# Gated delta rule kernel: substitution coefficients and crossed gram blocks moved by small transfers through memory

### Which function is being tuned?

```python
qkv = _causal_dwconv_silu(x @ qkv_w.T, conv_w)
k = _l2norm(k); q = _l2norm(q) * DK ** (-0.5)
alpha = jnp.exp(jax.nn.log_sigmoid(x @ gk_w.T) / NORMALIZER)
beta = jax.nn.sigmoid(x @ b_w.T)
def step(Sstate, inp):
    q_t, k_t, v_t, a_t, b_t = inp
    Sstate = Sstate * a_t[..., None, None]
    v_pred = jnp.einsum('bhk,bhkv->bhv', k_t, Sstate)
    delta = (v_t - v_pred) * b_t[..., None]
    Sstate = Sstate + jnp.einsum('bhk,bhv->bhkv', k_t, delta)
    o_t = jnp.einsum('bhk,bhkv->bhv', q_t, Sstate)
    return (Sstate, o_t)
```

### What does the change do?

For steps 1 to 15 SyncE writes the eight diagonal blocks of the gram matrix to memory (`diag`), one transfer for each block, waits for all of them and reads them back broadcast to the 16 partitions of each block, again one transfer for each block. The betas are transposed once at the start, stored with 32 transfers, and read back negated for each step with eight transfers. VectorE then forms the squared norms and factors from the fetched rows (`key_factors`), ahead of the two products that finish q. Two transfers replace GpSimd's crossed copies. The product on TensorE, its copy on ScalarE, the masks and folds on VectorE and the spread on GpSimd are left in step 0 alone. GpSimd's masking of the decay rows moves ahead of its other work of the iteration.

```diff
                     load_rows(build)
+                    load_beta(build)
+                if build is not None:
+                    cross_gram(build)
...
+            def load_beta(step):
+
+                if step == 1:
+                    sp.wait_ge(beta_stored, 16 * NC * B * HKV)
+                else:
+                    nb_done.wait(sp, step - 1, 1)
+                for n in range(NB):
+                    own = slice(n * BLK, (n + 1) * BLK)
+                    rows = beta_rows[chunk(step), group(step), n].unsqueeze(0).broadcast_to([BLK, B, GRP * BLK])
+                    sp.dma_start(nbeta[own].rearrange("p b h t -> p b (h t)"), rows).then_inc(ld_nbeta, 16)
+
+            def cross_gram(step):
+
+
+                g = gram[step % 2]
+                gram_kept.wait(sp, step, 1)
+                if step:
+                    for n in range(NB):
+                        own = slice(n * BLK, (n + 1) * BLK)
+                        sp.dma_start(diag[step % 2, n].rearrange("b (t s) -> t b s", t=BLK), g[own, :, own]).then_inc(diag_stored, 16)
+                    sub_done.wait(sp, step - 1, 6)
+                    kk_chain.wait(sp, step - 1, 4)
+                    sp.wait_ge(diag_stored, 16 * NB * step)
+                    for n in range(NB):
+                        blocks = diag[step % 2, n].unsqueeze(0).broadcast_to([BLK, B, BLK * BLK])
+                        sp.dma_start(coef[n * BLK:(n + 1) * BLK, :, 0:BLK * BLK], blocks).then_inc(ld_coef, 16)
+                gh_ready.wait(sp, step - 2, 6)
+                sp.dma_start(gx[step % 2][sides[0]], g[sides[1], :, sides[1]]).then_inc(ld_gx, 16)
+                sp.dma_start(gx[step % 2][sides[1]], g[sides[0], :, sides[0]]).then_inc(ld_gx, 16)
...
+            sp.wait_ge(su["brow_kept"], 1)
+            for c in range(NC):
+                for b in range(B):
+                    for j in range(HKV):
+                        r0 = ((c * B + b) * HKV + j) * GRP
+                        sp.dma_start(beta_rows[c, j, :, b].rearrange("n (h t) -> h n t", h=GRP),
+                                     brow[r0:r0 + GRP].rearrange("p (n t) -> p n t", t=BLK)).then_inc(beta_stored, 16)
...
-                        gx_done.wait(pe, chain, 2)
+                        pe.wait_ge(ld_gx, 32 * (chain + 1))
...
-                if run and build is not None:
-                    for b in range(B):
-                        broadcast_rows(b)
...
+                pe.wait_ge(su["beta"], 1)
+                pe.transpose(bankY[0][:, P:2 * P], beta[:], ident).then_inc(su["brow"], 1)
...
-                    for b in range(B):
-                        keep_coef(build, b)
...
+                def key_factors():
+
+
+                    dve.wait_ge(ld_coef, 16 * NB * build)
+                    ts(kkr[:, 0], coef[:, :, 0:BLK * BLK:BLK + 1], EPS_K, None, ALU.add).then_inc(kk_chain.sem, 1)
+                    kk_chain.wait(dve, build, 1)
+                    nc.vector.reciprocal(kkr[:, 1], kkr[:, 0]).then_inc(kk_chain.sem, 1)
+                    tt(out=kkr[:, 2], in0=kkr[:, 0], in1=sel.unsqueeze(1).broadcast_to([P, B, BLK]), op=ALU.mult)\
+                        .then_inc(kk_chain.sem, 1)
+                    dve.wait_ge(ld_nbeta, 16 * NB * build)
+                    sub_done.wait(dve, build - 1, 6)
+                    kk_chain.wait(dve, build, 2)
+                    tt(out=coef[:, :, BLK * BLK:].rearrange("p b (h t) -> p b h t", h=GRP), in0=nbeta[:],
+                       in1=kkr[:, 1].unsqueeze(2).broadcast_to([P, B, GRP, BLK]), op=ALU.mult).then_inc(nb_done.sem, 1)
+                    kk_chain.wait(dve, build, 3)
+                    nc.vector.tensor_reduce(kk[:, 1], kkr[:, 2], AX.X, ALU.add).then_inc(kk_chain.sem, 1)
...
-                if build is not None:
+                if chain is None:
...
-                    if chain is None:
-                        dve.wait_ge(ld_cst, 16)
-                    for b in range(B):
-
-                        gram_kept.wait(dve, build, 1)
-                        tt(out=gbd[:, b], in0=G[:, b * P:(b + 1) * P], in1=blockdiag, op=ALU.mult).then_inc(gm_done.sem, 1)
...
                 if run and build is not None:
+                    key_factors()
                     silu(qT[bp_][:, 0:2], 2, 2, 2)
                     silu(qT[bp_][:, 2:4], 4, 2, 3)
...
-                def cross_gram():
-
-                    gram_kept.wait(pool, build, 1)
-                    gh_ready.wait(pool, build - 2, 6)
...
-                    nc.gpsimd.tensor_copy(gx[bp_][sides[0]], gram[bp_][sides[1], :, sides[1]]).then_inc(gx_done.sem, 1)
-                    gx_done.wait(pool, build, 1)
-                    nc.gpsimd.tensor_copy(gx[bp_][sides[1]], gram[bp_][sides[0], :, sides[0]]).then_inc(gx_done.sem, 1)
-                    gx_done.wait(pool, build, 2)
...
-                if build is not None:
-                    cross_gram()
-                    for b in range(B):
-
-                        gc_done.wait(pool, build, b + 1)
-                        spread_ready.wait(pool, (build - 1), b + 1)
+                if run and build is not None:
+                    mask_rows()
+                if chain is None:
+                    for b in range(B):
+
+                        pool.wait_ge(su["gc"], b + 1)
                         tt(out=spread[:, b, 0:BLK * BLK].rearrange("p (t s) -> p t s", t=BLK),
                            in0=gc[:, b].unsqueeze(1).broadcast_to([P, BLK, BLK]),
-                           in1=sel.unsqueeze(2).broadcast_to([P, BLK, BLK]), op=ALU.mult).then_inc(spread_done.sem, 1)
-                    bp_done.wait(pool, build, 1)
+                           in1=sel.unsqueeze(2).broadcast_to([P, BLK, BLK]), op=ALU.mult).then_inc(su["spread"], 1)
+                    nb_done.wait(pool, build, 1)
                     for b in range(B):
                         tt(out=spread[:, b, BLK * BLK:].rearrange("p (h t) -> p h t", h=GRP),
                            in0=bp[:, b].unsqueeze(2).broadcast_to([P, GRP, BLK]),
-                           in1=sel.unsqueeze(1).broadcast_to([P, GRP, BLK]), op=ALU.mult).then_inc(spread_done.sem, 1)
+                           in1=sel.unsqueeze(1).broadcast_to([P, GRP, BLK]), op=ALU.mult).then_inc(su["spread"], 1)
...
-                        coef_done.wait(pool, build, b + 1)
+                        if build == 0:
+                            pool.wait_ge(su["coef"], b + 1)
+                        else:
+                            nb_done.wait(pool, build, 1)
+                            pool.wait_ge(ld_coef, 16 * NB * build)
```

More of the change, by code:

```diff
@@ L178, in build_program @@
         crow = sb("crow", P)
+        brow = sb("brow", P)
+        nbeta = sb("nbeta", B, GRP, BLK)
+        kkr = sb("kkr", 3, B, BLK)
+        beta_rows = nc.dram_tensor("beta_rows", (NC, HKV, NB, B, GRP * BLK), F32, kind="Internal").ap()
+        diag = nc.dram_tensor("diag", (2, NB, B, BLK * BLK), F32, kind="Internal").ap()
         cum_rows = nc.dram_tensor("cum_rows", (NC, B, HKV, GRP * P), F32, kind="Internal").ap()
@@ L270, in build_program @@
             "gb", "z", "abs", "exp", "exp1", "ln", "lg0", "lg", "beta", "crow", "crow_kept", "ncum", "cum", "tab", "w", "pw", "one",
-            "x0", "wkv", "conv", "whi_kv", "wlo_kv")}
-        cum_stored = sem("cum_stored")
+            "x0", "wkv", "conv", "whi_kv", "wlo_kv", "gm", "gc", "kk0", "bp0", "spread", "rows", "coef", "brow", "brow_kept")}
+        cum_stored, beta_stored = sem("cum_stored"), sem("beta_stored")
+        diag_stored, ld_coef, ld_nbeta, ld_gx = (sem(n) for n in ("diag_stored", "ld_coef", "ld_nbeta", "ld_gx"))
         ld_rows = [sem("ld_rows0"), sem("ld_rows1")]
@@ L276, in build_program @@
             sig(n, 1) for n in ("w_hi_done", "w_lo_done", "wg_hi_done", "wg_lo_done"))
-        proj_ready, k_turned, v_turned, gram_ready, q_turned, spread_ready = (
-            sig("proj_ready", 6), sig("k_turned", 1, LAST_C), sig("v_turned", 1), sig("gram_ready", 1), sig("q_turned", 2),
-            sig("spread_ready", 2))
+        proj_ready, k_turned, v_turned, gram_ready, q_turned = (
+            sig("proj_ready", 6), sig("k_turned", 1, LAST_C), sig("v_turned", 1), sig("gram_ready", 1), sig("q_turned", 2))
         qk_ready, ks_ready, g_ready, h_turned = (
@@ L286, in build_program @@
             sig("y_ready", 1))
-        tap0_done, tanh_done, ktok_done, coef_done = (
-            sig("tap0_done", 6), sig("tanh_done", 3), sig("ktok_done", 1, LAST_C), sig("coef_done", 2))
+        tap0_done, tanh_done, ktok_done = sig("tap0_done", 6), sig("tanh_done", 3), sig("ktok_done", 1, LAST_C)
         qss_done, dexp_done, gtanh_done, hn_copied, ht_done = (
@@ L295, in build_program @@
         tap_sum, taps_done, silu_done = sig("tap_sum", 12), sig("taps_done", 6), sig("silu_done", 3)
-        gram_kept, gx_done = sig("gram_kept", 1), sig("gx_done", 2)
-        gm_done, gc_done, kk_chain, bp_done, v_done = (
```

(78 more changed lines are left out.)

### Where does the old version spend its time?

One profiled execution on the slowest core, in us unless ns is written; L12 is line 12 of the kernel. 1 busy time (PEld: TensorE's weight loads), 2 busy tenths in 40 slices (PEclk: granted clock), 3 DMA queues, 4 the chain that ended last, 5 costly groups with the idle time before them and its releaser, 6 DMA issues.

```text
span 652.4 us, 15567 instructions
## 1 busy us (share of the span) xinstructions
PE 595.6 (91%) x5073; PEld 490.3 (75%) x5073; DVE 551.9 (85%) x2056; ACT 442.6 (68%) x1510; POOL 322.7 (49%) x408
## 2 busy tenths in 40 slices
PE   6667899999989999999899999998999886999996
PEld 6555768776968787769687868696878663999995
DVE  2988989999999999999999999999999975555554
ACT  3434759796867697868676978686779695462331
POOL 2536282846472728374727293737272822143332
PEclk9668999999999999999999999999999997999999
DMA  7250100030111010201110101010000220000000
GB/s 241 101 98 5 62 1 34 2 82 1 35 34 35 32 33 3 80 4 33 34 47 20 34 3 34 1 34 9 26 8 29 92 103 0 2 1 2 17 18 33
DMA packets 11951, 23.85 MB, mean 37 GB/s; under 512 B 2144, under 2 KB 5600, under 8 KB 11488
## 3 DMA queue, kind: packets, MB, share of 16 engines
q1 hardware_dynamic: 11872, 22.87, 12.1%
HBM read 21.75 MB, written 1.11 MB: 35 GB/s over the span
## 4 chain that ended last, share of the span: by engine, by line
PE 67%; DVE 14%; issue 7%; ACT 7%; POOL 3%; DMA 0%; SPq 0%; POOLq 0%; DVEq 0%; ACTq 0%
PE bank L491 8%; PE bank L726 6%; PE bank L510 6%; PE bank L808 6%; PE bank L712 5%; PE bank L740 4%; DVE conv L1239 3%; PE bank L824 3%; PE bank L733 3%; ACT bank L997 2%; PE bank L621 2%; PE bank L689 2%; PE bank L702 2%; PE bank L592 2%; PE bank L612 2%
## 5 line engine op out<-in xcount | busy, mean ns | idle before, releaser
L1239 DVE SCALAR_TENSOR_TENSOR conv<-bank,w_conv,conv 128x256 f32<-128x256 f32 x288 | 128.7, 478 | 10.6 <-ACT conv L868 5.3
L1656 POOL TENSOR_TENSOR HF<-zsub,cst 128x256 f32<-128x256 f32 x32 | 22.5, 723 | 142.2 <-DVE zsub L1281 142.2
L1277 DVE TENSOR_TENSOR zprod<-sub,zsub 128x20 f32<-128x20 f32 (+15 forms) x512 | 81.2, 199 | 0.0
L1281 DVE TENSOR_REDUCE zsub<-zprod 128x4 f32<-128x20 f32 (+15 forms) x512 | 75.3, 188 | 0.0
L491 PE MATMUL bank<-xb_hi,w_hi 128*128 128x262 f32 x192 | 64.4, 336 | 6.2 <-ACT bank L997 4.6
L868 ACT ACTIVATE conv<-bank,w_conv 128x256 f32<-128x256 f32 x96 | 43.7, 469 | 29.0 <-PE bank L491 21.5
L510 PE MATMUL bank<-wo,OT 128*128 128x256 f32 x256 | 61.6, 385 | 0.0
L1552 POOL TENSOR_TENSOR rms<-ssum,pw 128x8 f32<-128x8 f32 x16 | 26.2, 1636 | 69.8 <-DVE ssum L1215 69.8
L491 PE MATMUL bank<-xb_lo,w_hi 128*128 128x262 f32 x192 | 56.4, 294 | 0.0
L491 PE MATMUL bank<-xb_hi,w_lo 128*128 128x262 f32 x192 | 56.0, 292 | 0.0
L1590 POOL TENSOR_TENSOR sub<-coef 128x256 f32<-128x256 f32 (+1 forms) x64 | 55.6, 888 | 0.0
(11 more groups left out here) (178 smaller groups left out, 1893.3 us busy)
## 6 DMA issues: line engine op xcount, KB each, us to landing
DT<-cum_rows SPq DMA_DIRECT2D x16, 512.0 KB, 4.9
w_raw<-wqkvT SPq DMA_DIRECT2D x3, 768.0 KB, 7.4
wg_raw<-wgT SPq DMA_DIRECT2D x4, 512.0 KB, 5.6
wo<-owT SPq DMA_DIRECT2D x4, 512.0 KB, 5.0
x_res<-xtok SPq DMA_DIRECT2D x2, 512.0 KB, 6.1
ff_all<-wgateT SPq DMA_DIRECT2D x1, 1024.0 KB, 4.7
ff_all<-wupT SPq DMA_DIRECT2D x1, 1024.0 KB, 8.3
ff_all<-wdownT SPq DMA_DIRECT2D x1, 1024.0 KB, 10.2
```

The source lines that it names most:

```text
L1239: stt(out=conv[:, m], in0=view[:, :, HALO - i:XW - i], scalar=w_conv[:, bj * TILES + m, TAPS - 1 - i:TAPS - i], in1=conv[:, m], op0=ALU.mu ...
L1277: tt(out=zprod[:, b, :, 0:t + 1], in0=sub[:, b, :, t, 0:t + 1], in1=zsub[:, b, :, 0:t + 1], op=ALU.mult).then_inc(z_prod.sem, 1)
L1281: nc.vector.tensor_reduce(zsub[:, b, :, t + 1], zprod[:, b, :, 0:t + 1], AX.X, ALU.add)\
```

### How fast was the old version?

| what | value |
|---|---|
| median of 3 runs (lowest to highest) | 656.79 us (655.52 to 657.9) |
| profiled execution: its time, its span | 654.17 us, 652.4 us |
| PE busy | 595.6 us (91%) |
| DVE busy | 551.9 us (85%) |
| ACT busy | 442.6 us (68%) |
| POOL busy | 322.7 us (49%) |
| chain that ended last, by engine | PE 67%, DVE 14%, issue 7%, ACT 7%, POOL 3% |
| from 75 to 540 us: DVE busy, PE busy, of 465.00 us | 435.13 us, 442.87 us |
| in the iteration shown below: product of the spread rows (PE, line 621), 4 matmul instructions | 1.34 us |
| the same: masks, folds and factors (DVE, lines 1303 to 1320 and 1335) | 2.1 us of busy time |
| the same: copy of the product (ACT, line 887) | 0.97 us |
| the same: crossed copies and spread (POOL, lines 1579 to 1620) | 2.3 us of busy time |

### Faster or slower?

New time over old: 1.126, so slower.

The changed kernel takes 738.83 us (median of 4 runs, 738.05 to 742.87), against 656.88 us before (now the median of 4 runs). The ratio is 1.126, with a 95% interval of 1.122 to 1.131: 82 us slower.

What follows compares the result with a forecast made beforehand. VectorE was taken to set the stretch where the change acts, with TensorE also nearly full. To 656.8 us it added about 51 us over 15 iterations and some 3 us for beta's stores: 711 us, range 680 to 742.

Steps and rivals of the forecast that it cites:

- The direction, and the place of the loss: VectorE's products for q: slower by over 0.3% with chance 0.91; what VectorE saves earlier goes into the wait.
- The length of the two rounds: SyncE's eight stores, then eight loads: 0.44 to 0.49 us per issue, landing 1.6 us after issue.
- That the number of transfers is what makes the rounds long: SyncE's two rounds of eight: each transfer issued in a row takes 0.44 to 0.49 us.
- The delay of the products for q: On VectorE, the products start near 322.7 us instead of 319.38 us, 3.3 to 3.5 us late.
- The step that was short: Everything behind the products for q on VectorE, and TensorE's join, slip with them; about 51 us over 15 iterations.
- The start and the end of the loop: The 32 stores of beta, 14 us of issuing, delay the first stores of blocks by some 3 us more.
- What the change removes on TensorE: 1.34 us of matmuls taken away on TensorE in each iteration, with no effect on the time in the sum.
- The fast way: Issue far below 0.44 us, both rounds within 7 us, VectorE keeps 1.1 us per iteration: about 641 us; faster, chance 0.06.

### Why was the prediction right, and where it was short?

The main cause of the loss is that VectorE, which runs in program order, has to wait for two rounds of eight small transfers each, the second round behind the landing of the first. It waits 46.6 us in 15 iterations for the last loads. With all the transfers kept but nobody waiting for them or using what they fetch, the kernel took 675.0 us, 1.036 times the kernel before, instead of 738.8 us, 1.126 times. The second cause is on TensorE: its granted clock falls to half behind its own wait for VectorE. With the wait for the transfers kept and TensorE filled with five matmuls in each iteration whose values nobody uses, the kernel took 710.8 us, 1.092 times before. With the wait for the transfers gone and TensorE filled as well it was 1.011 times, and that last 0.011 stays open.

- **The direction, and the place of the loss** were right. The prediction put it at VectorE's products for q, which can't start before the loads have landed, and said that what VectorE saves ahead of them goes into the wait. In the trace of after VectorE has 25 us less work (527.3 against 551.9) and the kernel is 82 us slower.
- **The length of the two rounds** was nearly right. The prediction took 0.44 us of SyncE for each transfer and 1.6 us of landing, and had the rows in VectorE's hands some 10.3 us after the start of the gram matrix's copy. Measured were 0.42 us for an issue (median), 1.4 us of landing for the stores and 1.8 for the loads, and 10.95 us on average over 13 iterations. The five small operations take 1.0 us, forecast as 1.1. Single iterations are worse: in one, SyncE waited 3.1 us from the end of its last store's issue to its first load.
- **That the number of transfers is what makes the rounds long** was a premise, and the runs bear it out: with four transfers in each round and not eight, the wait fell to 1.3 us in all and the kernel took 673.9 us. That run halved the bytes too, but 2 KB and 32 KB cost SyncE the same 0.42 us.
- **The delay of the products for q**, given as 3.3 to 3.5 us in each iteration, was 4.1 us (12.0 us behind the start of the gram matrix's copy, where it was 7.9).
- **The step that was short** is that what stands behind the products for q, on VectorE and in the join on TensorE, slips with them: the sum let the rest of the iteration slip, but keep its length. It grew by 2.0 us, 26.7 us against 24.7. TensorE waits for VectorE in that place, 4.5 us on average of 15 waits, and behind it the granted clock is 0.50 (1.2 GHz) where it was 1.00 before. A join that took 1.14 us takes 1.97. With the filling matmuls the rest went back to 24.4 us. The spans of the two profiled executions, 737.1 and 652.4 us, differ by 84.7 us, of which 79 lie in the 13 intervals between step 2 and step 15: 4.1 us each ahead of the products for q and 2.0 each behind them. In those 13 intervals the forecast had 44 us, so it missed 26 us there by the longer rest and 9 by the longer delay.
- **The start and the end of the loop** were put too high, which hid a part of that. For the first and the last iteration and the 32 stores of beta the forecast had 10 us. SyncE took 11.1 us for those stores, forecast as 14, and the first round began 3.7 us behind the start of its gram matrix's copy, where 0.4 us is usual, so it was late by about the 3 us forecast. But up to step 2's copy the kernel had lost only 2.0 us in all, and 3.9 us more came behind the last copy.
- **What the change removes on TensorE** was taken as off the path, with no price. That was wrong in the other direction from what one expects: the removed product of 1.34 us kept TensorE busy ahead of a wait. Without the wait for transfers, and without the product, four of the iterations still lasted some 3 us longer than before, at a mean clock of 0.76 in the stretch behind TensorE's wait. With one to four filling matmuls in each iteration ahead of that wait the kernel fell from 1.036 to 1.011 times before.
- **The fast way**, that small transfers are issued in far less than 0.44 us, didn't come about: the blocks cost SyncE 0.42 us at the median whether they carry 2 KB or 32 KB, and the 32 stores of beta 0.35 us each.

The forecast of 711 us, 680 to 742, held the measured time only near its upper end, since the clock was missing from the sum. That 738.8 us lies inside owes something to the width of the range.

### What carries over to other kernels?

Before work of engines is replaced by small transfers, count the issues and the rounds: the engine that issues takes its time for each (0.42 us here), each dependent round adds its landing (1.4 and 1.8 us here), and the last of them must arrive before the engine that runs in order reaches its wait. Then look at who waits for that engine. If TensorE's idle time grows there, even by work taken away from it, read the granted clock of the stretch behind, in each iteration, and price that stretch at the lower level.

### What did the runs show that I had not expected?

Extra work made a kernel faster: 75 matmuls of 128x512 whose values nobody uses took it from 1.126 to 1.092 times the kernel before. The granted clock of the whole span rose with them from 0.89 to 0.96.

Taking work away made another one slower. With no wait for the transfers, TensorE reaches its wait for VectorE 1.1 us earlier than before the change, since the product of 1.34 us is gone, and VectorE's result comes 0.4 us later; its idle time there grows from 1.47 to 2.98 us, the clock behind it falls from 1.00 to 0.76 over 14 us, and the iteration lasts 34.2 us where it lasted 31.5 (figures of the iteration that builds step 5).

A median says little of a round. The stores land in 1.4 us at the median, but in up to 3.5 us, and VectorE waits for the slowest of sixteen transfers; its longest wait is 5.1 us, with a mean of 3.1 (46.6 us in 15).

The page of after gives PEclk of 7 to 9 tenths in nearly every slice, 0.89 over the span, where it was 0.97 before. Only short stretches show that this is 1.00 for most of an iteration and 0.50 for the rest: 0.63 over 14 us is what some 10 us at 0.50 and 4 at 1.00 make, and 0.76 what some 7 and 7 make. The Trainium skill, "DMA: Bandwidth & Descriptors", section "Rules for kernel authors", advises to put many small transfers together into one large one, since below 64 KB mostly overhead is paid. The runs agree as far as they go: transfers of 2 and 32 KB cost the same 0.42 us of issuing, and halving their number took the wait from 46.6 to 1.3 us. No run here puts the eight into one.
